# Class-token gather with all 128 contraction rows, and new priorities for the order of the work

### Which function is being tuned?

```python
affinity = jax.nn.softmax(logits, axis=-1).transpose(0, 2, 1)
gating, index = jax.lax.top_k(affinity, k)                   # k = 65 // 16 * 2 = 8 per expert
x_in = jnp.take_along_axis(x[:, None, :, :], index[..., None], axis=2)
h = jax.nn.gelu(jnp.einsum('bekd,edh->bekh', x_in, w1) + b1[None, :, None, :])
x_e = jnp.einsum('bekh,ehd->bekd', h, w2) + b2[None, :, None, :]
weighted = gating[..., None] * x_e
...
out = out.at[jnp.arange(Bx)[:, None], idx_flat].add(vals_flat)
```

### Which lines change?

`OHcT`, the one-hot matrix of the class tokens, gets 128 rows. GpSimd fills it with zeros once at the start; ScalarE still writes its first 8 rows. The matmul of line 1526 now takes all 128 rows of the class tokens' tile and of `OHcT`, 120 of them times zero. The four numbers of the due times and nearly all of `FIRST` are others, so the pieces of all four engines stand in another order. The rest is as it was.

```diff
-SKEW, LAYER, ROUND, FEED = 98.6, -759.3, 963.4, 2886.8
+SKEW, LAYER, ROUND, FEED = -48.1, -709.2, -128.0, 3781.2
...
-        "moe8": 2417, "moe9": 1477, "norm2": -2599, "norm3": -2961, "oh": -2279, "ohc": -1520, "ohg": -34,
+        "moe8": 2638, "moe9": 2110, "norm2": -2919, "norm3": -2016, "oh": -4171, "ohc": -1848, "ohg": -3745,
...
-        "xin0": -1301, "xin2": -1207,
+        "xin0": 1701, "xin2": -2721,
...
-        OHcT = sb("OHcT", [IMG, SLOTS * D])
+        OHcT = sb("OHcT", [D, SLOTS * D])
...
-        N_SET = 1 + 4 + 2 * STREAMS
+        N_SET = 1 + 5 + 2 * STREAMS
...
-            for z in (qx[0], EX[0], EcT[0], xc[0], *r1, *LC):
+            for z in (qx[0], EX[0], EcT[0], xc[0], OHcT, *r1, *LC):
                 pool.memset(z[:], 0.0).then_inc(set_pool.sem, 1)
...
-                        act.copy(OHcT[:].rearrange("p (i e s) -> p s i e", i=IMG, s=SLOTS)[:, 4 * u:4 * u + 4],
+                        act.copy(OHcT[0:IMG, :].rearrange("p (i e s) -> p s i e", i=IMG, s=SLOTS)[:, 4 * u:4 * u + 4],
...
-                        ins = pe.transpose(ps[:, IMG * i:IMG * (i + 1)], OHcT[:, D * i:D * (i + 1)],
+                        ins = pe.transpose(ps[:, IMG * i:IMG * (i + 1)], OHcT[0:IMG, D * i:D * (i + 1)],
...
-                    mm(ps[:, :], nn[h][0:IMG, TILES, :], OHcT[:, 2 * D * t:2 * D * (t + 2)], start=True, stop=False)
+                    mm(ps[:, :], nn[h][:, TILES, :], OHcT[:, 2 * D * t:2 * D * (t + 2)], start=True, stop=False)
```

More of the change, by code:

```diff
@@ L201 @@
     "pe": {
[7 rows of a table removed]
[7 rows of a table added]
     },
     "act": {
[6 rows of a table removed]
[5 rows of a table added]
     },
     "dve": {
[7 rows of a table removed]
[7 rows of a table added]
     },
     "pool": {
-        "cls1": 1114, "clsx": -568, "ffn": 2159, "keys": 994, "norm3": -2016, "sum0": 263, "sum1": -1066,
-        "sum2": -1001, "sum3": 3441,
+        "cls1": 3254, "clsx": -1868, "ffn": 1170, "keys": 2210, "norm3": -4421, "sum0": 2165, "sum1": -1819,
+        "sum2": -169, "sum3": 4911,
     },
```

### What does the profiler show before the change?

How to read it: one execution, slowest core, us unless ns; L and a number is a source line. 1 busy time by engine, 2 the same in 40 slices (tenths; PEclk the granted TensorE clock), 3 DMA queues, 4 the chain that set the end, 5 groups by cost and what they waited for, 6 DMA issues and landing times.

```text
span 1135.4 us, 21626 instructions
## 1 busy us (share of the span) xinstructions
PE 952.7 (84%) x6360; PEld 650.5 (57%) x6360; DVE 833.5 (73%) x3059; ACT 849.2 (75%) x3529; POOL 428.6 (38%) x433
## 2 busy tenths in 40 slices
PE   6999999988887788888987887787877887879967
PEld 2444665555555565566744665555555565656736
DVE  0358678688988888995566688688888988887422
ACT  0466778789999989756666776899899999866333
POOL 1123344346555544423122334555446555422000
PEclk9999999999999989999878898899999999979768
DMA  8776442510000000010000000000000000000000
GB/s 291 248 245 216 154 163 59 163 35 2 1 1 1 1 2 1 30 59 1 1 21 1 1 21 1 1 1 1 1 1 1 2 1 1 2 1 1 5 15 20
DMA packets 35307, 50.34 MB, mean 44 GB/s; under 512 B 2040, under 2 KB 33017, under 8 KB 34809
## 3 DMA queue, kind: packets, MB, share of 16 engines
q1 hardware_dynamic: 32312, 42.91, 12.1%
q10 hardware_dynamic: 2880, 6.06, 1.6%
HBM read 46.83 MB, written 2.13 MB: 43 GB/s over the span
## 4 chain that ended last, share of the span: by engine, by line
ACT 31%; PE 30%; DVE 30%; issue 4%; POOL 3%; DMA 1%; ACTq 0%; DVEq 0%; POOLq 0%
ACT P L825 15%; PE pp L1273 6%; DVE st L955 5%; PE ring L1441 4%; DVE nn L1131 4%; DVE A L991 3%; PE ring L1429 3%; ACT hT L876 3%; PE ring L1528 2%; POOL P L677 2%; PE S L1344 2%; ACT xT L742 2%; PE ring L1526 2%; PE ring L1541 2%; DVE mx L1019 2%
## 5 line engine op out<-in xcount | busy, mean ns | idle before, releaser
L825 ACT ACTIVATE P<-S,mx 128x65 f32<-128x65 f32 x1024 | 304.3, 322 | 39.5 <-DVE mx L1019 38.4
L677 POOL TENSOR_TENSOR P<-P,sm 128x520 f32<-128x520 f32 x128 | 135.6, 1060 | 329.5 <-DVE sm L984 328.8
L825 ACT ACTIVATION_READ_ACCUMULATOR P<-S,mx 128x1 f32 x1024 | 218.8, 214 | 0.0
L1429 PE MATMUL ring<-xT,w1s 128*128 128x264 f32 (+1 forms) x512 | 153.0, 422 | 31.8 <-ACT qT L742 20.1
L1441 PE MATMUL ring<-w2s,hT 128*128 128x128 f32 (+1 forms) x1280 | 161.5, 280 | 0.8 <-ACT hT L876 0.8
L991 DVE TENSOR_REDUCE A<-P 128x65 f32<-128x520 f32 x128 | 137.5, 1074 | 28.2 <-POOL P L677 27.3
L1441 PEld LDWEIGHTS ring<-w2s,hT 128*128 128x128 f32 (+1 forms) x1280 | 144.4, 175 | 21.4 <-issue 9.4
L1273 PE MATMUL pp<-pix,wpm 128*128 128x512 f32 x288 | 133.9, 606 | 12.3 <-DMA pix<-x_main 10.1
L1344 PE MATMUL S<-kX,qT 64*64 64x260 f32 x1024 | 88.5, 416 | 57.7 <-ACT P L825 49.1
L1429 PEld LDWEIGHTS ring<-xT,w1s 128*128 128x128 f32 x512 | 93.8, 202 | 68.2 <-ACT qT L742 26.0
L876 ACT ACTIVATE hT<-ring,vec 128x256 f32<-128x256 f32 (+1 forms) x256 | 110.4, 487 | 10.1 <-PE ring L1429 9.9
(11 more groups left out here) (167 smaller groups left out, 1945.6 us busy)
## 6 DMA issues: line engine op xcount, KB each, us to landing
pix<-x_main SPq DMA_DIRECT2D x48, 768.0 KB, 4.5
out<-nn SPq DMA_DIRECT2D x16, 128.0 KB
row<-rows ACTq DMA_DIRECT2D x4, 384.0 KB, 4.6
wpm<-wp_main SPq DMA_DIRECT2D x1, 1152.0 KB
w1s<-w ACTq DMA_DIRECT2D x4, 256.0 KB, 4.9
w2s<-w ACTq DMA_DIRECT2D x4, 256.0 KB, 5.6
ew1s<-ew ACTq DMA_DIRECT2D x1, 1024.0 KB, 5.7
ew2s<-ew ACTq DMA_DIRECT2D x1, 1024.0 KB, 7.0
```

The source lines that it names most:

```text
L677: pool.tensor_tensor(P[g][:], P[g][:], sm[g][:].unsqueeze(2).broadcast_to([D, HEADS, SEQ]), ALU.mult).then_inc(p_mul.sem, 1)
L825: i = act.activation(P[g][:, k, :], S[:, k // 4, SEQ * (k % 4):SEQ * (k % 4 + 1)], ACT.Exp, bias=mx[g][:, k:k + 1], accum_out=sm[g][:, k:k ...
L1429: mm(ps[:, 0:width(j)], w1s[:, l, D * f:D * (f + 1)], zT[h][:, cols(j)], start=True, stop=True).then_inc(J.filled, 1)
```

### How fast was the old version?

| what | before |
|---|---|
| median of 3 runs | 1139.74 us (1135.14 to 1140.19) |
| the profiled execution: its own time, its span | 1137.36 us, 1135.4 us |
| busy share of the span: TensorE matmul, VectorE, ScalarE, GpSimd | 84%, 73%, 75%, 38% |
| mean granted TensorE clock over the span | 0.935 of full speed |
| chain of work that ended last: ScalarE, TensorE, VectorE | 31%, 30%, 30% |
| chain that ended last, from 1000 us on: the gather, lines 1528 and 1526 | 10.3%, 8.9% |

### What was predicted before the run?

TensorE was taken to set the pace at the gathers, nearly alone in the last 90 us. Gains of 11, 3 and 4 us made about 18, counted as 12, with the new order at nothing: 1127 us, range 1105 to 1147.

### What happened to the run time?

Run time went down by 3.9%.

The changed kernel takes 1092.83 us (median of 4 runs, 1089.28 to 1096.49) against 1139.74 us (1135.14 to 1140.19): the ratio is 0.961, with a 95% interval of 0.957 to 0.965. The profiled execution took 1093.56 us, its span is 1091.4 us, and its mean granted clock is 0.964.

What follows compares the result with a forecast made beforehand.

Steps and rivals of the forecast that it cites:

- The mechanism of the clock: In the gathers: if an 8-row matmul counts as idling, filling its rows keeps TensorE's clock up; 3.8 us per slow gather.
- the clock's term: Gathers: about 11 us at the end, 3 in expert matmuls behind, 4 in the first iteration; 18, counted as 12.
- the price of the new order: On every engine: the rows can't price the changed order, so it was put at nothing, several us either way.
- The rival: Clock falls from TensorE's waits for ScalarE's copies, padding changes nothing, new order stalls layers; near 1150 us; slower had 0.19.
- The zero fill: On GpSimd, once at the start behind the first loads: costs nothing.

### Why the time fell, and where the prediction was wrong

Stages are named here as follows. The overlap runs from the last class-token score of the first iteration to the fifth of the second: the first iteration's expert stage runs there beside the second's first layer. Ahead of it stand the patch embedding and the layers of the first iteration, behind it the other layers of the second, and the end is mostly the last expert stage.

**The main cause is two causes of the same size.** With the 128-row gather alone, in the old order, the kernel went from 1138.64 to 1118.20 us, because TensorE's clock stayed up (mean granted clock 0.952 instead of 0.935). With the new order alone and 8 rows it went to 1118.11 us, mostly because TensorE waited less (169.9 us idle instead of 182.7). Both together gave 1092.83 us against 1139.74 us, 47 us. The two alone add up to 41 us (20.4 + 20.5), each with an interval of 4 to 5 us either way, so the 6 us between are not shown to be more than noise.

**The mechanism of the clock was right.** The prediction said that a matmul with 8 of 128 rows may count as idling, so that a busy TensorE falls to half clock, and that filling the rows with zeros keeps the clock up. With the padding alone TensorE spent 40 us less at half clock, which is 20 us of time; stretches at half clock that begin within a gather went from five (68 us) to one (3.4 us). And with the rows swapped inside the same gathers, 128 for the class tokens and 8 for the patch tokens, with equal columns and the order of before, the kernel took 1139.26 us, and its profiled execution had a clock of 0.933, like the kernel before. So a shift in time is ruled out, and the number of rows, of a matmul and of its weight load together, is shown to be the cause. The prediction read the clock as falling mostly at the gathers; in the whole trace of before that holds for 68 of the 148 us at half clock.

**The size of the clock's term was too small, and it was placed wrongly.** The prediction counted 18 us if all came and took two thirds of it, 12 us, because some falls of the clock seemed to come from idling. Measured were 20.4 us. Of the 18 us, 14 were counted at the end and 4 in the overlap; the padding alone shortened these stages by 9.0 and 10.1 us. At the end the sum was too high: it took all four pieces of three gathers for slow, 3.8 us a gather, but in the trace of before the three stood only 2.9, 3.5 and 2.7 us above the 4.2 us of a gather at full clock. That the cut by a third brought the 14 us near to the 9.0 is luck. The term that was mis-sized is the overlap: TensorE is busy there for 208 of 243 us, and the 10.4 us of matmul time that the padding saved came off the stage almost whole, though other streams run beside the gathers.

**The step that failed is the price of the new order.** The prediction put it at nothing, with several us either way, because the rows could not price it. It brought 20.5 us alone, and 25 us on top of the padding (1118.20 to 1092.83). With the padding in place, the new order in the overlap alone took the kernel to 1103.04 us, and the new order everywhere but there to 1105.47 us. The trace of before did show room: TensorE idled 35 us in the overlap, and ScalarE, the busiest engine of the layers behind it (254 of 277 us), was busy for only 167 of 243 us in it. With the padding in place, the new order shortened the overlap from 232.8 to 219.2 us: TensorE idled 27.7 instead of 35.5 us there, and some matmul work moved into the layers behind, which did not grow by it. The new order brings the second iteration's first stream on earlier (it reaches its second layer at 664 instead of 676 us); that this is what fills the holes fits the traces, but no run moves that stream alone.

**The rival was wrong in both halves.** It said that the clock falls because TensorE waits, so that the padding does nothing, and that the new order stalls the layers, ending near 1150 us. The padding alone moved the time by 20 us, and the layers ahead of the overlap and behind it became shorter by 5.3 and 4.0 us with the new order alone. Waits may still be behind half clock that the padding leaves, 107 us of 148.

**The zero fill costs nothing, as said.** It is one GpSimd instruction of 950 ns, 2.5 us after the start; with the padding alone TensorE's first matmul waited for its input until 9.2 us, against 9.3 us before.

Left open: which of the moved pieces matter within the overlap, why the new order gains 12.7 us outside it, and what lowers the clock in the 79 us at half clock that remain. Idling of TensorE would fit: in the 5 us before the longest of the stretches that remain (from 964.6 us on) it was busy for 2.31 us. So would other matmuls of few rows, which stay in the kernel: the scores of the attention have 64 rows, the transposes behind the gathers 64 and 8. No run here takes either away.

### What carries over to other kernels?

Look at the granted clock stage by stage, not only at busy shares: where TensorE is busy and the clock is low, look for matmuls with few rows, and try filling the rows with zeros, which cost no TensorE time here, with the columns unchanged (fastest matmul 592 ns with 128 rows, 587 ns with 8). When a change replaces the order of the work, look at the idle time of the engines in the stage where streams overlap, above all of the engine that is busiest in the next stage. It shows the room and not the gain: here TensorE idled 35 us in that stage, and the new order won 13.6 us of its length. "Unknown" is not "nothing". Change such parts one at a time, because two gains of equal size can hide behind one number.

### What was not expected of the hardware?

TensorE can be busy without a gap in the records and still sit at half clock. In the kernel before it was busy for 10.00 of 10 us, and the granted clock was 0.53:

```profile
1048.00:1058.00 10.00, 10.00 (x36) 6.38 (x35) 3.79 (x18) 4.01 (x10) 2.98 (x2) 0.53 0.00 0
```

With the padding alone, the same gather ran at full clock, though TensorE had small gaps:

```profile
1040.00:1050.00 10.00, 9.16 (x66) 7.46 (x67) 5.23 (x24) 5.11 (x13) 2.99 (x2) 1.00 0.00 0
```

A matmul takes longer at half clock, so these two busy shares alone do not compare the load. What went before does. The clock of the first kernel fell at 1048.6 us, 0.9 us into the gather; here are the 5 us up to there, and then the same stretch of pieces with the padding alone:

```profile
1043.60:1048.60 5.00, 3.69 (x26) 2.21 (x24) 2.15 (x14) 3.18 (x8) 0.00 (x0) 1.00 0.01 2
```

```profile
1036.42:1041.42 5.00, 3.69 (x26) 2.40 (x25) 2.15 (x14) 3.08 (x8) 0.00 (x0) 1.00 0.01 2
```

TensorE was busy for 3.69 of 5 us in both, at full clock, and only the first kernel fell, for the 13.6 us from 1048.6 us on. The Trainium skill, "TensorE: Matmul & The Clock Gate", Part 1: The HAM clock gate, says that the clock is set by how busy the engine has been recently. At this place time in matmuls alone does not tell the two kernels apart; the measurement decides, and here the rows that a matmul uses count as well. It was also new that zeros count as work: 120 of the 128 rows are multiplied by zero, and the clock stayed up.
